# A two-layer graph network on one core: edge phases without loops, edge records kept in SBUF

**Profiler page.** The page is one execution under the profiler, slowest core; times in us unless marked ns, Lnnn a source line. Parts: engine busy times, 40 slices in busy tenths (PEclk is TensorE's granted clock), DMA queues, the critical chain, the costliest instruction groups (busy, mean ns, idle before and its releaser), DMA issues.

```text
span 6682.6 us, 157850 instructions
## 1 busy us (share of the span) xinstructions
PE 5568.7 (83%) x28978; PEld 4384.0 (66%) x28978; DVE 4914.3 (74%) x12762; ACT 3186.7 (48%) x9443; POOL 4020.5 (60%) x4217
## 2 busy tenths in 40 slices
PE   8978888888888888879999997888888888888840
PEld 4556666666666666668888886666666667667730
DVE  4479999999999999965555554666666666666678
ACT  3445555555555555523333334555555555555510
POOL 1166676666776667733333335777777777777720
PEclk9999999999999999989999997988899888888875
DMA  5689999999999999941121113666666656666655
GB/s 172 211 254 280 277 284 277 280 277 278 285 279 279 278 279 281 284 137 60 59 60 60 59 60 101 162 161 161 162 160 161 159 155 162 157 157 160 161 146 159
DMA packets 1175432, 1258.72 MB, mean 188 GB/s; under 512 B 513374, under 2 KB 992946, under 8 KB 1174706
## 3 DMA queue, kind: packets, MB, share of 16 engines
q0 software_dynamic: 225280, 713.91, 37.1%
q1 hardware_dynamic: 695986, 300.67, 16.8%
q10 hardware_dynamic: 253440, 238.01, 10.3%
HBM read 922.58 MB, written 329.37 MB: 187 GB/s over the span
## 4 chain that ended last, share of the span: by engine, by line
PE 30%; DVE 26%; issue 21%; SPq 10%; POOL 5%; DMA 4%; ACT 2%; DVEq 2%; ACTq 0%; POOLq 0%
PE bank L711 27%; DVE prod L1017 6%; DVE sred L1025 6%; POOL Gf L498 4%; DVE acc L1139 4%; PE bank L714 3%; SPq L366 3%; SPq L358 2%; SPq L371 2%; DVE ev L1123 2%; SPq L361 2%; DMA Gf<-kv_tab,ef 2%; DMA Gf<-ft_tab,ef 1%; DVE accr L1109 1%; DVE scan L1086 1%
## 5 line engine op out<-in xcount | busy, mean ns | idle before, releaser
L711 PE MATMUL bank<-ev,oh 128*128 128x264 f32 x7040 | 2120.1, 427 | 286.2 <-DVE ev L1123 285.8
L498 POOL DMA_INDIRECT Gf<-kv_tab,ef x1760 | 1765.8, 1003 | 782.1 <-issue 423.3
L498 POOL DMA_INDIRECT Gf<-ft_tab,ef x1760 | 1805.4, 1026 | 556.7 <-issue 507.6
L711 PE MATMUL bank<-qs,oht 128*128 128x256 f32 (+1 forms) x7040 | 1504.8, 330 | 327.2 <-DVE prod L1017 271.9
L711 PEld LDWEIGHTS bank<-ev,oh 128*128 128x128 f32 x7040 | 1355.5, 205 | 527.8 <-DVE ev L1123 340.4
L711 PEld LDWEIGHTS bank<-qs,oht 128*128 128x128 f32 x7040 | 1155.0, 204 | 636.2 <-DVE prod L1017 362.0
L711 PE MATMUL bank<-Gf 128*128 128x128 f32 (+3 forms) x7056 | 1281.2, 336 | 3.4 <-ACT Gf L533 2.0
L1123 DVE TENSOR_TENSOR ev<-Gf,ex 128x528 f32<-128x528 f32 x1760 | 1233.3, 701 | 20.6 <-ACT ex L623 19.9
L533 ACT ACTIVATE oht<-bank 128x512 f32<-128x512 f32 x880 | 523.4, 595 | 1471.9 <-PE bank L714 1256.5
L711 PEld LDWEIGHTS bank<-Gf 128*128 128x128 f32 x7056 | 1037.3, 192 | 174.6 <-issue 98.5
L563 ACT ACTIVATE absd<-lane,dloc 128x128 f32<-128x128 f32 x3520 | 1113.5, 390 | 26.0 <-DVE dloc L980 26.0
(11 more groups left out here) (118 smaller groups left out, 4533.8 us busy)
## 6 DMA issues: line engine op xcount, KB each, us to landing
sums<-acc ACTq DMA_DIRECT2D x1760, 132.0 KB
qs<-q_tab SPq DMA_DIRECT2D x880, 128.0 KB
ef<-in_edges SPq DMA_DIRECT2D x1760, 4.0 KB
Gf<-kv_tab,ef POOLq DMA_INDIRECT x1760
Gf<-ft_tab,ef POOLq DMA_INDIRECT x1760
Gf<-sums SPq DMA_DIRECT2D x196, 132.0 KB, 2.1
kv_tab<-Gf SPq DMA_DIRECT2D x98, 260.0 KB, 2.1
Gf<-in_x SPq DMA_DIRECT2D x196, 128.0 KB, 2.1
```

The source lines that it names most:

```text
L498: pool.indirect_dma_start(out=rows[layer][B.slot][:, c, :], out_offset=None, in_=tab, in_offset=bass.IndirectOffsetOnAxis(ap=ef[:, B.quad, ...
L711: return nc.tensor.matmul(o, a, r, start=first, stop=end)
```

**Timings so far.**

- time, median of 3 runs (lowest to highest): 6677.74 us (6660.21 to 6687.73)
- the profiled execution: time, span: 6685.1 us, 6682.6 us
- busy share of the span: TensorE, VectorE, ScalarE, GpSimd: 83%, 74%, 48%, 60%
- mean granted TensorE clock: 0.920 of full speed
- packets of the queue "instruction": 704, 5.77 MB, 0.3% of 16 engines

**Reference program.**

```python
def layer0(h, edge_bias, src, dst):            # then projection, norms and FFN
    score = einsum('ehd,ehd->eh', K[src], Q[dst]) / sqrt(HD) + edge_bias
    m  = segment_max(score, dst);  ex = exp(score - m[dst])
    out = segment_sum(ex / segment_sum(ex, dst)[dst] * V[src], dst)

def layer1(h, src, dst):                       # feat = h @ W_gat
    e  = leaky_relu(el[src] + er[dst], 0.2)
    m  = segment_max(e, dst);      ex = exp(e - m[dst])
    out = segment_sum(feat[src] * ex / segment_sum(ex, dst)[dst], dst)
```

**Change tried.** The lap loop of the edge phases is replaced by a Python loop over all blocks on every engine, so that block numbers, semaphore counts and addresses are constants. The tensor `ef` holds the edge records of all 110 blocks; layer 0 loads them, layer 1 reads them again, and `dloc` and `lk` are written over two of their fields, so that layer 1 does not make them either. The copy of `same` into `samec` goes; `bm` of layer 1 is made by one operation fewer; waits that other waits already imply are dropped on every engine (three are shown). In layer 1 GpSimd starts on the stores of the feature table in place of the edge loads.

```diff
-    def __init__(self, n, quad, lap, layer):
-        self.n, self.quad, self.lap, self.layer = n, quad, lap, layer
...
+    def __init__(self, n, layer):
+        self.n, self.layer, self.c = n, layer, n + layer * NB
+        self.par, self.quad, self.half = n % 2, n % 4, n // 2
+        self.slot, self.glap = n % RING[layer], n // RING[layer]
+        self.live = 0 <= n < NB
+    def on(self, k):
+        return Blk(self.n + k, self.layer)
...
-    with eng.Fori(1, whole) as i:
-        for k in range(4):
-            turn(Blk(i * 4 + k, k, i, layer))
...
-        ef = sb("ef", [P, 4, CH, 4], I32)
+        ef = sb("ef", [P, NB, CH, 4], I32)
...
+        dloc, lk = [ef[:, :, :, k].bitcast(F32) for k in (1, 2)]
... SyncE
             def edge_phase(layer):
+                for b in range(2 if layer == 0 else 0):
                     for s in range(ST):
+                        edge_rows(Blk(b, 0), s, tile(Blk(b, 0), s))
+                for b in range(NB):
+                    B, ahead = Blk(b, layer), Blk(b + 2, layer)
                     for s in range(ST):
-                        edge_rows(layer, blk_at(b, layer), s)
-                blocks(sp, layer, turn)
+                        q_rows(layer, B, s, tile(B, s))
+                        if layer == 0 and ahead.live:
+                            edge_rows(ahead, s, tile(ahead, s))
... GpSimd
-                    pool.wait_ge(efl[layer][B.quad], 16 * ST * (B.lap + 1))
+                    if layer == 0:
+                        pool.wait_ge(efl[B.quad], 16 * ST * (B.n // 4 + 1))
...
-                            in_offset=bass.IndirectOffsetOnAxis(ap=ef[:, B.quad, c, 0:1], axis=0),
+                            in_offset=bass.IndirectOffsetOnAxis(ap=ef[:, B.n, c, 0:1], axis=0),
...
-                blocks(pool, layer, turn)
+                for b in range(NB + 2):
+                    turn(Blk(b, layer))
...
+            pool.wait_ge(S_["m_sxh"], 16 * NT)
+            pool.wait_ge(S_["m_sft"], 32 * NT)
             edge_phase(1)
... ScalarE
-                wait(act, E_["qexp"], B.c * ST + 2 * g - 2)
... TensorE
-                wait(pe, E_["accd"], B.c * ST + s - 1)
... VectorE
-                wait(dve, E_["redd"], u - 1)
...
-            def sames(B):
-                wait(dve, E_["accd"], (B.c - 1) * ST)
-                V.tensor_copy(samec[:, B.par, :], same[:, bass.ds(B.n * ST, ST)]).then_inc(E_["samec_made"], 1)
...
-                            if s == 4:
+                            if s == 4 and layer == 0:
                                 places(C)
...
-                V.scalar_tensor_tensor(acc[:, B.par, s, :], prev, samec[:, B.par, s:s + 1], bank[4 + s % 2][:, 0:HV],
+                V.scalar_tensor_tensor(acc[:, B.par, s, :], prev, same[:, B.n * ST + s:B.n * ST + s + 1], bank[4 + s % 2][:, 0:HV],
```

More of the change, by code:

```diff
@@ L77 @@
 class Blk:
-    def __init__(self, n, quad, lap, layer):
-        self.n, self.quad, self.lap, self.layer = n, quad, lap, layer
[L83 to L96, removed]
-def step_at(B, s):
[L101 to L116, removed]
-    with eng.Fori(1, whole) as i:
-        for k in range(4):
-            turn(Blk(i * 4 + k, k, i, layer))
-    for b in range(whole * 4, NB + 2):
-        turn(blk_at(b, layer))
+    def __init__(self, n, layer):
[5 more added lines that the diff above has]
+        return Blk(self.n + k, self.layer)
+def step_at(B, s):
+    return B.on(s // ST), s % ST
 def tiles(eng, turn):
@@ L294, in build @@
             oht_cp oh0_made qexp prodd redd sadd smade s_tr scan_a rows_mm rows_cp row xy_cp cols_mm scan_b rx_made
-            r_exp r_mm rm_made m_tr dmade ex_made ev_made agg accd resc samec_made init0 init1""".split():
+            r_exp r_mm rm_made m_tr dmade ex_made ev_made agg accd resc init0 init1""".split():
             E_[name] = sem(name)
         qld = [sem(f"qld{s}") for s in range(ST)]
-        efl = [[sem(f"efl{layer}{k}") for k in range(4)] for layer in range(2)]
+        efl = [sem(f"efl{k}") for k in range(4)]
         acs = [[sem(f"acs{layer}{p}") for p in range(2)] for layer in range(2)]
@@ L354, in _, with tile, q_rows @@
             sp.wait_ge(S_["path_dve"], 1)
-            def q_rows(layer, B, s):
-                t = sp.value_load(tile_row[0:1, bass.ds(B.n * ST + s, 1)], min_val=0, max_val=NT - 1)
+            def tile(B, s):
+                return sp.value_load(tile_row[0:1, bass.ds(B.n * ST + s, 1)], min_val=0, max_val=NT - 1)
+            def q_rows(layer, B, s, t):
                 tab, w = (q_tab, D) if layer == 0 else (er_tab, H)
@@ L361, in q_rows, with edge_rows @@
                 sp.dma_start(qs[:, s, 0:w], tab[bass.ds(t * P, P), :]).then_inc(qld[s], 16)
[L363 to L367, removed]
+            def edge_rows(B, s, t):
+                m = nc.s_assert_within(sp.snap(B.n * ST + s - t), 0, NSPAN,
                                        skip_runtime_bounds_check_because="step = span + tile")
-                if s == 0:
-                    wait(sp, E_["smade"], B.c - 3)
-                sp.dma_start(ef[:, B.quad, 2 * s:2 * s + 2, :],
+                sp.dma_start(ef[:, B.n, 2 * s:2 * s + 2, :],
                              edges[bass.ds(m * P, P), :].rearrange("p (k f) -> p k f", f=4)
-                             ).then_inc(efl[layer][B.quad], 16)
+                             ).then_inc(efl[B.quad], 16)
             def edge_phase(layer):
-                def turn(B):
-                    ahead = B.next().next()
+                for b in range(2 if layer == 0 else 0):
                     for s in range(ST):
[L379 to L384, removed]
+                        edge_rows(Blk(b, 0), s, tile(Blk(b, 0), s))
+                for b in range(NB):
+                    B, ahead = Blk(b, layer), Blk(b + 2, layer)
                     for s in range(ST):
-                        edge_rows(layer, blk_at(b, layer), s)
-                blocks(sp, layer, turn)
+                        q_rows(layer, B, s, tile(B, s))
+                        if layer == 0 and ahead.live:
+                            edge_rows(ahead, s, tile(ahead, s))
                 for par in range(2):
@@ L487, in turn @@
                 def turn(B):
-                    if not live(B):
+                    if not B.live:
                         return
-                    pool.wait_ge(efl[layer][B.quad], 16 * ST * (B.lap + 1))
+                    if layer == 0:
+                        pool.wait_ge(efl[B.quad], 16 * ST * (B.n // 4 + 1))
                     for c in range(CH):
-                        if c % 2 == 0 and not (isinstance(B.n, int) and B.n < ring):
+                        if c % 2 == 0 and B.n >= ring:
                             pool.wait_ge(E_["ev_made"], (B.c - ring) * ST + c // 2 + 1)
@@ L557, in distances @@
             def distances(B, g):
-                n = B.c * 4 + g
-                act.wait_ge(E_["dloc_made"], B.c + 1)
-                wait(act, E_["oh_made"], n - 1)
+                if B.layer == 0 and g == 0:
+                    act.wait_ge(E_["dloc_made"], B.n + 1)
                 for k in range(4):
                     act.activation(absd[:, g % 2, k, :], lane[:, :], ACT.Abs, scale=-1.0,
-                                   bias=dloc[:, B.quad, 4 * g + k:4 * g + k + 1]).then_inc(E_["ohd"], 1)
+                                   bias=dloc[:, B.n, 4 * g + k:4 * g + k + 1]).then_inc(E_["ohd"], 1)
             def onehots(B, g):
-                n = B.c * 4 + g
-                wait(act, E_["agg"], (B.c - 4) * ST + 2 * g + 2)
-                act.wait_ge(E_["ohd"], 4 * n + 4)
+                act.wait_ge(E_["ohd"], 16 * B.c + 4 * g + 4)
                 act.activation(oh[:, B.quad, 4 * g:4 * g + 4, :].rearrange("p c n -> p (c n)"),
@@ L631, in turn @@
                 def turn(B):
-                    A = B.prev()
+                    A = B.on(-1)
                     for s in range(ST):
-                        if s == 1 and live(A):
+                        if s == 1 and A.live:
                             row_values(A)
-                        if s == 2 and live(A):
+                        if s == 2 and A.live:
                             rescale(A)
-                        if s == 6 and live(B):
+                        if s == 6 and B.live:
                             links(B)
-                            if live(B.next()):
-                                first_node(B.next())
+                            if B.on(1).live:
+                                first_node(B.on(1))
                         if s % 2 == 0:
                             C, r = step_at(B, s + 4)
-                            if live(C):
+                            if C.live:
                                 turned(C, r // 2)
                             C, r = step_at(B, s + 6)
-                            if live(C):
+                            if C.live:
                                 distances(C, r // 2)
@@ L650, in turn @@
                             C, r = step_at(B, s + 5)
```

(139 more changed lines are left out.)

21 lines of the change are left out of this document (removed).

**Predicted.** VectorE was taken to bound layer 0 and GpSimd layer 1. Gains of 143 + 8 + 10 = 161 us, less a few us for new waits, gave a forecast of 6520 us, range 6430 to 6600.

**Effect.** The kernel now needs 2.4% less time.

The kernel after takes 6508.62 us (median of 10 runs, 6500.86 to 6515.32), the kernel before beside it 6668.98 us (10 runs, 6639.93 to 6690.12): a ratio of 0.9761, 95% interval 0.9742 to 0.978, or 160 us less. The profiled execution after took 6503.89 us, with a span of 6502.1 us.

What follows compares the result with a forecast made beforehand.

Steps and rivals of the forecast that it cites:

- The turns of the loop in layer 0: VectorE's once-a-lap waits in layer 0's edge phase, for nothing shown and for ScalarE's copy, vanish when written out: 143 us.
- The copy of `same`: In layer 0 VectorE's copy, 13.6 us in the 2,000 us stretch, goes; its tail overlaps, so about 8 us gained.
- the dropped waits: The waits that are dropped lie under running instructions and give nothing.
- The room that GpSimd leaves: In layer 0 GpSimd's 1386 gathers need about 1,718 of 2,000 us; a block can shrink to about 21.8 us.
- The start of layer 1: Eight edge loads, 1.24 us apart on the sync queue, no longer precede layer 1's first gather: about 10 us.
- This layer keeps its pace: In layer 1 GpSimd's gathers and gaps fill all 1,800 us; edge loads and VectorE's small operations lie off that path.
- The rival: Transfers, 88% busy, already set layer 0's rate; only the start is won, about 6668 us; chance within 0.5%: 0.06.

**Why the prediction was right.**

The forecast was 6520 us, range 6430 to 6600, against 6668.98 us measured for before and 6508.62 us for after. The main cause is the turn of the hardware loop, the jump from the end of a lap back to its start: writing the edge phases out, with all else left as it was, took 6514.78 us where before took 6664.91, that is 150 us, and the rest of the change added some 6 us to that.

**The turns of the loop in layer 0, forecast 143 us: right in kind, measured 133.** VectorE sets the pace of layer 0 and stood still once a lap of four blocks, 83.7 us in the 22 laps looked at, and once more for a copy of ScalarE, 28.8 us. The prediction read both as the turn. Written out, both waits are gone and the layer is 133.0 us shorter, whether the rest of the change is there (2423.5 us) or not (2423.4). Laps of eight blocks halved the number of waits and left each at 3.9 us. The size was 10 us too large because the waits were spread over all 110 blocks: the loop makes only 26 laps and jumps back 25 times, and 25 x 112.5 / 22 = 128. The other 5 us are busy time of VectorE, 2393.1 us in layer 0 before and 2387.1 written out.

The Trainium skill, page "Runtime: NRT & Kernel Launch", section "Instruction fetch mechanics", says that instructions are fetched ahead in sequence, and that a taken branch to code outside the window makes the engine wait for a fetch. The trace of before agrees: at each of the 25 jumps back of layer 0 VectorE takes up no further instruction for 3.9 us on average (one issued before the jump still runs), and two or three packets of the queue "instruction" start in that time, 60 in all (at the layer's mean rate, 406 packets in 2,556 us, it would be 15). At the end of the last lap, where the loop is left without a jump, VectorE goes on after 0.05 us. With the edge phases written out and nothing else changed, more bytes of instructions are loaded in the whole program (6.81 MB, before 6.13) and VectorE does not wait for them. The packets don't show which engine they are for, and no run changed the fetch alone, so that the stop is the fetch is likely and not isolated.

**The copy of `same`, forecast 8 us: right by itself, nothing in sum.** With the copy and all dropped waits still in place, the written-out kernel's layer 0 is equal to 0.1 us. That the dropped waits give nothing was right. The copy did cost time: over 80 blocks of layer 0, written out, VectorE's next instruction started 5.6 us later for it, which is 7.7 us for 110 blocks. But the change lays `lk` among the edge records, and the operation that makes `arep` from it became longer. Its group over the same 2,000 us of layer 0, with the phases written out and nothing else, then in the kernel after (count, busy us, mean ns of one):

```profile
L1003 DVE TENSOR_SCALAR arep<-lk 128x128 f32<-128x128 f32 x92 | 20.2, 220 | 0.0
...
L965 DVE TENSOR_SCALAR arep<-ef 128x128 f32<-128x128 f32 x92 | 24.4, 265 | 0.0
```

It now takes 3.7 us more of the 80 blocks, and two other operations whose inputs the change moved take 0.9 us more each, so the gain is used up. The prediction put this cost at nothing.

**The room that GpSimd leaves: right that it suffices, with a figure that did not follow.** The prediction said that a block could shrink to about 21.8 us before GpSimd binds. Its own numbers (1,718 us for 1386 gathers, 16 to a block) make 19.8 us; the trace after, with 1.016 us a gather and 0.30 us of gap, makes 21.1. The block came to 21.74 us, which VectorE's work alone fills.

**The start of layer 1, forecast 10 us: measured 10.4.** From the last store of the middle to the first gather it took 12.8 us and takes 2.4, because the edge records are already there. With the phases written out only, it stayed at 12.7. The forecast was eight edge loads at 1.24 us; that distance was read in the midst of the layer, between an edge load and a load of `er` rows. At the start sixteen edge loads go out in 18.1 us, 1.13 us apart, which is 9 us for eight; that the number came so near is partly luck.

**"This layer keeps its pace" (layer 1, where GpSimd binds): wrong, by 42 us between the traces.** That GpSimd binds layer 1, before and after, was right; that its pace is fixed was not. A gather took 1.026 us on average and takes 1.002, and 1760 x 0.024 is the 42 us. Between the medians it is less: of their 160 us, 133 are layer 0 and 10 the start, and the middle and the end take 4 back, which leaves an estimate of some 20 for the pace of layer 1, if the other stages take what they take in the traces. Three causes were tried. The second load of the edge records is not it: put back into the kernel after, it leaves the mean at 1.002. VectorE's small operations are a smaller matter: put back into the kernel after, they make 1.012 and 17 us by the trace, 10.5 us between the medians. Leaving the loop is enough by itself: 1.002 with both in place.

How the loop reaches the gathers can be seen in the timelines. VectorE and GpSimd of the kernel before (start and duration in us), at two places: in the first the product `ev` (both inputs in SBUF) starts just ahead of a gather, in the second just behind one. VectorE first, then GpSimd:

```profile
5003.41 0.70 DVE L1123 TENSOR_TENSOR ev<-Gf,ex 128x528 f32<-128x528 f32 x1
...
5007.90 0.70 DVE L1123 TENSOR_TENSOR ev<-Gf,ex 128x528 f32<-128x528 f32 x1
```

```profile
5002.20 0.94 POOL L498 DMA_INDIRECT Gf<-ft_tab,ef  x1 [0.30 <-issue]
5003.44 1.49 POOL L498 DMA_INDIRECT Gf<-ft_tab,ef  x1 [0.30 <-issue]
...
5007.74 0.94 POOL L498 DMA_INDIRECT Gf<-ft_tab,ef  x1 [0.30 <-issue]
```

The gather that starts 0.03 us after `ev` takes 1.49 us; the one that starts 0.16 us ahead of it takes 0.94. Over 1,800 us of layer 1, gathers that start within 0.6 us after the start of an `ev` have a mean of 1.183 us before and 1.172 after, all others 0.952 and 0.949. The lengthening goes down with the distance: over the layer before it is 0.43 us for gathers that start 0.1 to 0.2 us behind an `ev`, 0.05 us at 0.5 to 0.6, and under 0.01 us beyond. An `ev` that starts during a gather is not longer (0.701 us, others 0.704). What changed is how many gathers fall behind an `ev`: 33% before, 24% after, 27% with the phases written out and nothing else changed, 29% in the kernel after with the small operations put back, 34% with laps of eight blocks. The sum over the layer of what exceeds 0.945 us falls from 142 to 101 us, which is the gain between the traces.

The Trainium skill, page "SBUF — State Buffer", section "Who interferes with whom", says that a VectorE instruction with two SBUF inputs contends with a GpSimd instruction that reads SBUF, and that the order of issue decides which one is held up; it also says that a probe saw no DMA stalled by such a product. The timelines agree with the first, 1.183 against 0.952 us, and not with the last: these gathers are DMAs that GpSimd issues. No run took `ev` away from the gathers, so this cause is read from the trace and not isolated. Why the loop moves more gathers behind an `ev` stays open: the lengthening is spread evenly over the four blocks of a lap (1.038, 1.027, 1.018 and 1.028 us).

**The rival fell.** It said that the transfers, busy 88% of the time, already set the rate of layer 0, so that the turns were time to catch up. Over the same 2,000 us they moved 279 GB/s before and 297 after, and VectorE waits for them 0.9 us.

The sum, 161 us against 160 between the medians, is closer than its terms, and that is luck: 18 us too many stood in layer 0 (143 and 8 against 133), and the pace of layer 1, 42 us by the traces and some 20 by the medians, was put at nothing. That the time fell into the range is not luck: the turn alone is worth 133 us.

**What to carry to other kernels.**

A wait for nothing that comes back once a lap on the engine that sets the pace points to the loop's turn: count the jumps back, not the blocks, multiply by the length of the wait, and add what the wait for the next engine's copy behind it costs. Dropped waits, a dropped copy and records kept in SBUF were worth 10 us here by the traces and 6 by the medians, at the start of layer 1; leaving the loops was worth 150. When an array is laid into another one to save work, look at what its readers then take (here 265 ns in place of 220). An engine that issues without a break can still gain, when its work falls differently in time against that of another engine: compare the mean of its instruction with what it takes undisturbed (here 1.026 and 0.95 us) before calling its pace fixed.

**What the runs showed of the hardware that was not expected.**

A turn of the loop costs VectorE about 3.8 us of waiting in layer 0, and longer laps make it dearer (5.3 us of layer 0 per jump back with four blocks a lap, 6.8 with eight).

Whether an engine stops at its jump, taking up no further instruction, went with the number of instructions that the trace has of it in one lap. TensorE is left out, as its next record starts before its jump ends:

| | instructions of a lap in the trace | stop at a jump back, mean |
|---|---|---|
| GpSimd, four and eight blocks a lap | 131 and 260 | 0.2 us |
| VectorE, layer 1, four blocks | 317 | 0.2 us |
| ScalarE, layers 0 and 1, four blocks | 365 and 366 | 3.5 and 2.7 us |
| VectorE, layer 0, four blocks | 408 | 3.9 us |
| SyncE, layers 0 and 1, four blocks | 445 and 466 | 3.7 and 2.9 us |
| VectorE, layers 1 and 0, eight blocks | 623 and 795 | 3.1 and 3.9 us |

No lap between 317 and 365 was run. On the shorter ones the jump is cheap, 0.2 us. So GpSimd, which binds layer 1, does not stop at its jumps, and what the loop cost layer 1 came another way.

A gather of 128 rows on GpSimd takes 0.95 us undisturbed, or up to 1.5 us (kernel before) when it starts while VectorE multiplies two SBUF operands.
